# Preparing the first sequence of an attention stage earlier in the stage before it

### Which function is being tuned?

```python
x = _layernorm(x + head_mixing_attention(x))        # entmax over heads
x = _layernorm(x + stack_of_6_layers(x))            # windowed attention and gelu ffn, each with a token shift
x = _layernorm(x + rotary_attention(x))             # below
x = _layernorm(x + causal_attention_and_experts(x))

# rotary_attention, 16 heads of 8 features, 256 tokens
kv = _ln(x, kvn_w, kvn_b) @ kv_w + kv_b
k, v = split_heads(kv)
q = split_heads(_ln(x, qn_w, qn_b) @ q_w + q_b)
q, k = _rotary(q, x, rh_w, rh_b), _rotary(k, x, rh_w, rh_b)   # radius from x @ rh_w
qn, kn = _ln(q, ln_w, ln_b), _ln(k, ln_w, ln_b)
attn = softmax(einsum('bhqd,bhkd->bhqk', qn, kn) / sqrt(8))
a = einsum('bhqk,bhkd->bhqd', attn, v)
return merge_heads(a) @ out_w + out_b
```

### What was edited?

`DONE` is now half a unit behind the last `keep` of the last turn, so all steps of the preparation stand 7.5 units earlier in the lists of all engines: ahead of the last turn's softmax and product with V, its output projection and its ffn, where they stood between and behind those before. Two more steps are appended, `heads split`: VectorE splits group 0 and GpSimd group 1 of the first sequence (8 heads) in the last turn, and these two are taken out of the stage of heads. The tiles of the split, `whole` and `parts`, now lie in weight buffers of the stack that layer 5 doesn't use. GpSimd makes `top_parts`, `topT` and `chosen` in the head mixer; in the stage of heads it clears `head_k`, which VectorE did, and ScalarE fills `V_pad`, which GpSimd did.

```diff
@@ -215,6 +215,7 @@
             pool.memset(runs[:, :, 0:1], 0.0).then_inc(runs_made, 1)
             zeroed.clear(pool)
             rotary.make(pool)
+            heads_zeroed.make(pool)
             pool.wait_ge(half_made, 1)
             pool.wait_ge(*var_made(0, 1))
             pool.tensor_tensor(rstd[:], veps[:], neg_half[:, 0:TILES], ALU.pow).then_inc(rstd_made.sem, 1)
...
+    DVE_SPLITS, EARLY_SPLITS, SPLIT_STEPS, SLOTS = 1, 2, 9, 8
...
-        self.bias, self.w_rad, self.b_rad, self.w_ln = (tables[False][n] for n in ("bias", "w_rad", "b_rad", "w_ln"))
+        self.bias, self.w_rad, self.b_rad, self.w_ln, self.b_ln = (tables[False][n] for n in ("bias", "w_rad", "b_rad", "w_ln", "b_ln"))
...
+
+    def borrow(self, weights):
+
+        self.whole = weights["wv"][:, 0, 0:512].rearrange("p (g c t h d) -> p g c t h d", g=4, c=2, t=HALVES, h=4)
+        self.parts = weights["wqk"][:, 0].rearrange("p q c n -> p (q c n)").bitcast(BF16) \
+            .rearrange("p (g c t h s d) -> p g c t h s d", g=4, c=2, t=HALVES, h=4, s=self.SLOTS)
+
+    def split(self, own, i, g):
+
...
+            for c in range(2):
+                link.free(own.tensor_tensor(whole[:, g, c], t1[:].rearrange("p t (c h d) -> p t c h d", c=2, d=D)[:, :, c, group, :],
+                                            bc(bc(self.b_ln[:], 1, 4), 1, HALVES), ALU.add))
+            link.settle()
+        flat = lambda ap: ap.rearrange("p t h d -> p (t h) d")
+        link(own.tensor_scalar(whole[:, g, 0], whole[:, g, 0], 1.0 / float(D) ** 0.5, None, ALU.mult))
+        for part, times in ((0, 3), (1, 3), (2, 2)):
+            for c, slots in ((0, slice(3 * part, 3 * part + times)), (1, slice(part, SLOTS, 3))):
+                last = own.tensor_copy(parts[:, g, c].rearrange("p t h s d -> p (t h) s d")[:, :, slots, :], bc(flat(whole[:, g, c]), 2, times))
+                if part < 2:
+                    link.free(last)
+            if part < 2:
+                link.settle()
+                left = whole[:, g].rearrange("p c t h d -> p (c t h) d")
+                took = parts[:, g].rearrange("p c t h s d -> p (c t h) s d")[:, :, 4 * part, :]
+                link(own.tensor_tensor(left, left, took, ALU.subtract))
+        last.then_inc((self.dve_split if g < self.DVE_SPLITS else self.pool_split).sem, 1)
...
+    def make(self, eng):
+        chosen = self.chosen
+        eng.memset(self.top_parts[:], 0.0).then_inc(self.rows_made, 1)
+        eng.memset(self.topT[:], 0.0).then_inc(self.rows_made, 1)
+        self.k.wait(eng)
+        rows = lambda part: bc(self.k["identb"][:, 4 * part:4 * part + 4], 2, P)
+        eng.tensor_tensor(chosen[:], rows(0), rows(1), ALU.add).then_inc(self.rows_made, 1)
+        eng.wait_ge(self.rows_made, 3)
+        eng.tensor_tensor(chosen[:], chosen[:], rows(2), ALU.add).then_inc(self.rows_made, 1)
...
-        DONE = PERIOD * (TURNS - 1) + max(AT["xdone"][0] - PERIOD, AT["keep"][-1]) + 8
-        AFTER = {"whole": (0,), "wflip": (0.8,), "result": (1.2,), "x": (1.7,), "x1": (4.4,), "xh": (7.1,), "xT": (7.6,), "xTkeep": (7.7,), "rad": (8.0,),
-                 "qkv": (9.0, 10.7), "rope": (12.3, 13.3, 14.3, 15.6, 17.0), "root": (18.5,), "last": (19.5,)}
+        DONE = PERIOD * (TURNS - 1) + AT["keep"][-1] + 0.5
+        AFTER = {"whole": (0,), "wflip": (0.8,), "result": (1.2,), "x": (1.7,), "x1": (4.4,), "xh": (7.1,), "xT": (7.6,), "xTkeep": (7.7,),
+                 "rad": (8,), "qkv": (9, 10.7), "rope": (12.3, 13.3, 14.3, 15.6, 17), "root": (18.5,), "last": (19.5,), "split": (20.5, 20.6)}
         ORDER += [(DONE + at, TURNS - 1, "heads " + step, n) for step, row in AFTER.items() for n, at in enumerate(row)]
         ORDER = [s[1:] for s in sorted(ORDER)]
...
-                elif step.startswith("heads "):
+                elif step == "heads split" and n >= prep.DVE_SPLITS:
+                    if n == prep.DVE_SPLITS:
+                        prep.tables[False].wait(pool)
+                        pool.wait_ge(*prep.prep_step[False](0, prep.STEPS[False]))
+                        pool.wait_ge(*v_made(TURNS - B - 1, 4))
+                        pool.wait_ge(*proj_made(TURNS - B - 1, CHUNKS))
+                    prep.split(nc.gpsimd, 0, n)
+                elif step.startswith("heads ") and step != "heads split":
                     prep.pool(pool, 0, step[6:])
...
+                elif step == "heads split" and n < prep.DVE_SPLITS:
+                    prep.split(nc.vector, 0, n)
                 elif step == "heads result":
                     dve.wait_ge(*out_made(0, 1))
                     nc.vector.tensor_copy(X0[:, 0:HALVES, :], tr_ps[:, 0:HALVES, :]).then_inc(out_read.sem, 1)
-                elif step.startswith("heads "):
+                elif step.startswith("heads ") and step != "heads split":
...
-        whole = m.sb("whole", [G, 2, HALVES, 4, D])
-        parts = m.sb("parts", [G, 2, HALVES, 4, SLOTS, D], BF16)
+        parts = prep.parts
...
-        keys_cleared, values_cleared, rows_made = m.sem("keys_cleared"), m.sem("values_cleared"), m.sem("rows_made")
-
-        DVE_SPLITS = 1
-        SPLIT_STEPS = 9
-        (var2_made, rstd2_made, dve_split, pool_split, v_padded, qk_made, qk_kept, s_made, top_made, top_split, topT_made,
+        keys_cleared, values_cleared, rows_made = m.sem("keys_cleared"), m.sem("values_cleared"), zeroed.rows_made
+
+        DVE_SPLITS, dve_split, pool_split = prep.DVE_SPLITS, prep.dve_split, prep.pool_split
...
-        ORDER = [(i, step, n, i >= B) for _, i, step, n in ORDER if i or step not in PREPARATION]
-
-        def split_parts(own, link, i, g):
-
...
-            return last
+        ORDER = [(i, step, n, i >= B) for _, i, step, n in ORDER if i or (step not in PREPARATION and (step != "split" or n >= prep.EARLY_SPLITS))]
...
         @block.gpsimd
         def _(pool):
-            for lo, hi, value in ((0, D, 0.0), (D, D + 1, 1.0), (D + 1, HP, 0.0)):
-                pool.memset(V_pad[:, :, :, :, lo:hi], value).then_inc(values_cleared, 1)
-
-            pool.memset(top_parts[:], 0.0).then_inc(rows_made, 1)
-            pool.memset(topT[:], 0.0).then_inc(rows_made, 1)
-            rows = lambda part: bc(identb[:, 4 * part:4 * part + 4], 2, P)
-            pool.tensor_tensor(chosen[:], rows(0), rows(1), ALU.add).then_inc(rows_made, 1)
-            pool.wait_ge(rows_made, 3)
-            pool.tensor_tensor(chosen[:], chosen[:], rows(2), ALU.add).then_inc(rows_made, 1)
-            splits = [Chain(pool, pool_part, i) for i in range(TURNS)]
+            for g in range(G):
+                pool.memset(head_k[:, 4 * g:4 * g + 4, :].bitcast(F32), 0.0).then_inc(keys_cleared, 1)
...
-                    split_parts(nc.gpsimd, splits[i], i, n).then_inc(pool_split.sem, 1)
+                    prep.split(nc.gpsimd, i, n)
...
         @block.scalar
         def _(act):
+            nc.scalar.activation(V_pad[:].rearrange("p i t h d -> p (i t h) d"), bc(ident[:, 0:HP], 1, 2 * HALVES * H), ACT.Copy, scale=0.0) \
+                .then_inc(values_cleared, 1)
+            act.wait_ge(values_cleared, 1)
+            nc.scalar.activation(V_pad[:, :, :, :, D].rearrange("p i t h -> p (i t h)"), ident[:, 0:2 * HALVES * H], ACT.Copy, bias=1.0, scale=0.0) \
+                .then_inc(values_cleared, 1)
             for i, step, n, causal in ORDER:
                 if causal and step == "xTkeep":
                     tables[causal].wait(act)
@@ -1480,9 +1515,6 @@
             tt, ts, red = nc.vector.tensor_tensor, nc.vector.tensor_scalar, nc.vector.tensor_reduce
             heads = lambda ap, h: ap.rearrange("p t (h d) -> p t h d", h=h)
 
-            for g in range(G):
-                nc.vector.memset(head_k[:, 4 * g:4 * g + 4, :], 0.0).then_inc(keys_cleared, 1)
-            splits = [Chain(dve, dve_part, i) for i in range(TURNS)]
...
-                        dve.wait_ge(values_cleared, 3)
+                        dve.wait_ge(values_cleared, 2)
...
             zeroed = Zeroed(early)
+            heads_zeroed = HeadsZeroed(early, stack)
             prep = HeadPrep(nc, early, X, X0, neg_half, ident, {False: rotary})
+            prep.borrow(weights)
```

More of the change, by code:

```diff
@@ L139, in layer_norm, with head_mixer @@
     dve.wait_ge(*rstd_made(turn, 1))
-def head_mixer(nc, a, X, neg_half, first, zeroed, rotary, fetch_later):
+def head_mixer(nc, a, X, neg_half, first, zeroed, rotary, heads_zeroed, fetch_later):
     H, D = 16, 8
@@ L417, in __init__ @@
         (self.var_made, self.rstd_made, self.var0_made, self.rstd0_made, self.xh_made, self.xT_made, self.xT_kept, self.qkv_made,
-         self.qkv_kept, self.hvar_made, self.hstd_made, rot_prep, cau_prep), self.signals = m.signals(
+         self.qkv_kept, self.hvar_made, self.hstd_made, rot_prep, cau_prep, self.dve_split, self.pool_split, dve_part, pool_part), \
+            self.signals = m.signals(
             var_made=1, rstd_made=1, var0_made=1, rstd0_made=1, xh_made=1, xT_made=1, xT_kept=1, qkv_made=2, qkv_kept=2,
```

(63 more changed lines are left out.)

### What did one profiled run look like?

How to read it: one execution, slowest core, us unless ns; L and a number is a source line. 1 busy time by engine, 2 the same in 40 slices (tenths; PEclk the granted TensorE clock), 3 DMA queues, 4 the chain that set the end, 5 groups by cost and what they waited for, 6 DMA issues and landing times. The chain is left out here.

```text
span 772.7 us, 20210 instructions; the slowest of 8 cores (768.1 to 772.7 us)
## 1 busy us (share of the span) xinstructions
PE 625.2 (81%) x7800; PEld 396.3 (51%) x7800; DVE 596.9 (77%) x1266; ACT 439.2 (57%) x853; POOL 462.5 (60%) x551
## 2 busy tenths in 40 slices
PE   9206569999999999999999999966366878795994
PEld 6106236565656565665556565644233445563563
DVE  4998469999898989899898989865687666652445
ACT  2020348678687868787776878763255655562220
POOL 4910698888888897989888888921455151500000
PEclk9656779999999999999999999997669989898898
DMA  5800001010600241043006001010050000000000
GB/s 142 237 3 0 0 2 49 24 29 25 164 26 26 52 137 50 2 122 90 27 26 163 26 27 44 8 50 1 17 165 1 1 1 1 2 2 1 1 0 15
DMA packets 33682, 34.02 MB, mean 44 GB/s; under 512 B 6577, under 2 KB 26034, under 8 KB 33586
## 3 DMA queue, kind: packets, MB, share of 16 engines
q1 hardware_dynamic: 32864, 32.37, 15.2%
q10 hardware_dynamic: 722, 0.35, 0.2%
HBM read 21.44 MB, written 0.26 MB: 28 GB/s over the span
## 5 line engine op out<-in xcount | busy, mean ns | idle before, releaser
L846 POOL TENSOR_TENSOR stack_rn<-stack_ss,all_neg_half 128x8 f32<-128x8 f32 x96 | 166.1, 1735 | 17.1 <-DVE stack_ss L1081 17.1
L852 POOL TENSOR_TENSOR stack_t<-stack_qc,turned_sinq 128x256 f32<-128x256 f32 x192 | 140.6, 757 | 29.7 <-ACT stack_qc L890 28.7
L956 PE MATMUL stack_q_ps<-early_wqk,stack_XT 128*128 128x512 f32 x192 | 105.6, 636 | 7.2 <-DVE stack_qk L1100 6.6
L903 ACT COPY early_QK<-stack_tr_ps 128x512 f32<-128x512 f32 x96 | 56.9, 593 | 51.5 <-PE stack_tr_ps L968 48.2
L968 PEld LDWEIGHTS stack_tr_ps<-all_first_ident,stack_qk 128*128 128x128 f32 x384 | 45.6, 142 | 54.2 <-issue 29.5
L1081 DVE TENSOR_REDUCE stack_ss<-stack_sq 128x8 f32<-128x512 f32 x96 | 65.0, 677 | 8.8 <-ACT stack_sq L886 8.1
L968 PE MATMUL stack_tr_ps<-all_first_ident,stack_qk 128*128 128x128 f32 x384 | 60.8, 282 | 12.6 <-DVE stack_qk L1100 11.8
L886 ACT ACTIVATE stack_sq<-stack_q_ps 128x512 f32<-128x512 f32 x96 | 58.6, 611 | 6.3 <-PE stack_q_ps L956 6.3
L890 ACT COPY stack_qc<-stack_q_ps 128x512 f32<-128x512 f32 x96 | 56.1, 598 | 10.2 <-PE stack_q_ps L956 9.8
L857 POOL TENSOR_TENSOR stack_t<-stack_t 128x512 f32<-128x512 f32 x48 | 61.1, 1272 | 0.0
L916 ACT COPY early_PT<-stack_s_ps 64x512 f32<-64x512 f32 x96 | 55.7, 581 | 5.1 <-PE stack_s_ps L994 3.9
(11 more groups left out here) (327 smaller groups left out, 1527.4 us busy)
## 6 DMA issues: line engine op xcount, KB each, us to landing
stack_V<-stack_V SPq DMA_DIRECT2D x24, 384.0 KB, 3.5
early_wqk<-in_wqkv SPq DMA_DIRECT2D x12, 512.0 KB, 7.0
early_wv<-in_wqkv SPq DMA_DIRECT2D x6, 512.0 KB, 8.9
early_wo<-in_wo SPq DMA_DIRECT2D x6, 512.0 KB, 11.1
early_w<-in_w SPq DMA_DIRECT2D x6, 341.0 KB, 9.2
stack_V<-stack_V SPq DMA_DIRECT2D x24, 64.0 KB, 3.2
early_w<-in_w SPq DMA_DIRECT2D x6, 192.0 KB, 7.1
late_moe_w_g<-in_moe_w_g SPq DMA_DIRECT2D x1, 1024.0 KB, 9.7
```

What stands on the lines that cost most here:

```text
L846: pool.tensor_tensor(rn[:, n, :], ss[:, n, :], neg_half[:, 0:8], ALU.pow).then_inc(rn_made.sem, 1)
L852: last = pool.tensor_tensor(o, x, s, ALU.mult)
L903: copy(QK[:, :, 2 * g:2 * g + 2, W + t * P:W + (t + 1) * P], tr_ps[:].rearrange("p (z c) x -> p z c x", z=2)) \
L956: mm(bank(i, step, n)[:], hT(n % 2), wqk[:, p, n // 2].rearrange("p c n -> p (c n)"), start=True, stop=True) \
```

### How fast was the old version?

| | before |
|---|---|
| time, median of 3 runs | 774.56 us (774.54 to 774.79) |
| the profiled execution: its own time | 774.6 us |
| span of its slowest core (all 8: 768.1 to 772.7) | 772.7 us |
| busy: PE / DVE / ACT / POOL | 625.2 / 596.9 / 439.2 / 462.5 us |
| stretch 534 to 545 us: PE / DVE / ACT / POOL busy | 6.95 / 9.68 / 2.79 / 0.70 us |
| stretch 548 to 560 us: PE / DVE / ACT / POOL busy | 1.47 / 8.32 / 1.27 / 7.81 us |
| granted TensorE clock, 508 to 522 / 534 to 545 / 548 to 560 us | 0.96 / 0.69 / 0.65 |

### Faster or slower?

New time over old: 0.9972, so close to no change.

| | before | after |
|---|---|---|
| time, median of 10 runs each | 774.71 us | 772.75 us |
| ratio to the kernel before | | 0.9972, 95% interval 0.9960 to 0.9984 |
| the profiled execution: its own time | 774.6 us | 772.69 us |
| span of its slowest core | 772.7 us | 770.8 us |

A forecast was written before the change was run, and what follows sets the result against it. Two successive chains were taken to bound the change: the last turn up to the result's copy, then barrier to first scores. The heads' 5.2 us minus the stack's 2.3 gain 2.9: 771.6 us, range 769.3 to 774.4.

The forecast's parts named there:

- The start of the heads gives 5.2 us: From the stack's end to the heads' first scores: about 4 us instead of 9.2, a gain of 5.2 us.
- The step that laid TensorE's wait of 7.5 us ahead of the transposes to clearing and splitting alike: Start of the heads: TensorE idles 7.49 us ahead of the transposes because clearing and splitting come first.
- The last turn pays 2.3 us: Second sequence's last turn: moved preparation and splits make the stack end 2.3 us later.
- Up to the output projection's add: Last turn, up to the add behind the output projection: the sum of costs and time given back is 1 us later.
- the second norm ahead of the softmax's sums: Last turn, VectorE: the second norm, six operations, now stands before the sums and costs 1.8 us more.
- The result and first norm ahead of the softmax's shift: Last turn: VectorE's 5.12 us wait takes result's copy and first norm (2.7 us); their tail delays the shift about 1.0.
- The stretch from the last probabilities to the add: Last turn: transposes and projections ahead of the product with V add 1.2 us; the add's earlier start gives back 3.0.
- From that add to the copy: Last turn's ffn: head variance, final scaling and split cost 2.7 us; the final add, freed from the scaling, gives 1.4.
- The split lengthens the ffn chain: Last turn's ffn: the split (3.3 to 4.2 us) enters the chain with head variance and final scaling, together costing 2.7.
- Nothing else pays: Whole kernel: only the stack's 2.3 us are set against the heads' 5.2, so the whole gains 2.9 us.
- The strongest way to the other side, waits piling up on VectorE in the last turn to 7 us,: Last turn: waits in VectorE's in-order list reach 7 us, exceeding the heads' gain; then 776.4 us; chance of slower 0.08.
- the two large terms: The heads' start gains 5.2 us; the stack, through its last turn, ends 2.3 us later.

### Why was the prediction right?

The change made the kernel 0.28% faster (772.75 us against 774.71; ratio 0.9972, interval 0.9960 to 0.9984). The prediction said 771.6 us, faster, a gain of 2.9 us.

**Main cause.** The first scores of the heads come 3.9 us behind the last copy of the stack's result, where they came 9.6 us behind it (mean of eight cores): 5.7 us gained. This is the early split of the first head groups, with the preparation put early enough for it. With the two early splits alone taken out of the new kernel the distance was 7.4 us and the kernel took 776.42 us, 3.7 more than with them. With the clearing moved alone the distance also shrank only to 7.4 us and the kernel took 775.96 us, slower than before; with early splits and preparation but all the clearing at its old place the distance was 3.35 us and the kernel took 771.45 us, at least as fast as with the whole change. From the 5.7 us go 2.2 in the last turn, 1.6 in the head mixer and 0.5 behind the first score; 1.4 us are left on the mean core and 1.9 on the slowest.

Point by point:

- *The start of the heads gives 5.2 us.* Right, and small by 0.5. What was left at the barrier was as said: transposes, ScalarE's fill of `V_pad` (2.25 us from its start to its end, estimated 2.4), copies, scores.
- *The step that laid TensorE's wait of 7.5 us ahead of the transposes to clearing and splitting alike* holds for the kernel before only. Once the splits are done early, clearing can stay: VectorE and GpSimd clear beside the transposes. The fill of `V_pad` on ScalarE holds the copies back by 0.7 us (transposes done at 556.36, copies from 557.10).
- *The last turn pays 2.3 us.* Measured 2.2, but in part by luck, as its terms were off against each other. Up to the output projection's add the loss was 1.4 us, forecast 1.0. In it the second norm ahead of the softmax's sums cost 1.8, as said. The result and first norm ahead of the softmax's shift cost 0.6, forecast 1.0; they take 2.3 us themselves, not 2.7. The stretch from the last probabilities to the add shortened by 1.0, forecast 1.8: the add now starts 0.12 us behind the projection's end instead of 2.99, so 2.9 of the 3.0 us came back, and what now stands ahead of the product with V took about 1.9, forecast 1.2. From that add to the copy the loss was 0.8 us, forecast 1.3.
- *The split lengthens the ffn chain.* Wrong: without the two early splits the last turn took 46.6 us, with them 46.5. VectorE otherwise idles 4.1 us ahead of the first gelu's product, and the split takes 3.7 us. From the add to that product it is 7.9 us before, 9.6 both with the early splits and without them, and 8.0 with the preparation at its late place: what lengthens this chain by 1.8 us is the moved preparation (head variance and final scaling) alone.
- *Nothing else pays.* This is the step that failed, and the main reason why the gain was 2.0 us by the medians (1.4 on the mean core) instead of 2.9. The prediction had no term for the constants that GpSimd now makes in the head mixer. Its two 512-wide bf16 additions run beside VectorE's critical chain there: a 64-wide scaling took 0.95 instead of 0.20 us and a 1024-wide subtraction 2.76 instead of 1.88. With the constants back in the stage of heads both were at 0.20 and 1.88 on all cores, the stack began at 81.8 instead of 83.1 us, and the kernel took 771.37 us. On one core the scaling ended at 44.31 us where GpSimd's first addition ended at 44.26. The Trainium skill, "SBUF — State Buffer", section "Who interferes with whom", says that VectorE and GpSimd share one pair of SBUF ports, and that of two instructions that both need it the one that comes first holds it for its whole length; the trace agrees, with those two ends 0.05 us apart.
- *The strongest way to the other side, waits piling up on VectorE in the last turn to 7 us,* did not come. With the splits early but the preparation at its late place, the split stood ahead of the last add and the last turn took 47.9 us, 3.6 more than before. That kernel took 776.11 us, near the 776.4 of this rival, but not by its mechanism: 2.1 us of its loss lie behind the first score.

So the range held the time, and the right size of the two large terms carried it; the mixer's 1.6 us and the 0.5 us behind the first score were missed, and the larger gain at the start of the heads made up for 0.5 of these.

One thing stays open. Behind the first score nearly the same program took 212.0 us before, 212.5 after and 212.4 after without the early splits, but 214.1 us both with the clearing moved alone and with the preparation put back late. The granted clock of the first 200 us of that stretch was 0.897, 0.884, 0.883, 0.861 and 0.870 in these five. So the two kernels that lost most had the lowest clock, but what in the work before it sets the clock was not tried, and that the clock is the cause is not shown. The whole change is 3.2 and 3.4 us faster than those two kernels, and 1.6 us of that lie in this stretch.

### What carries over to other kernels?

Where a stage starts with work that only its first matmuls wait for, do that work in a wait of the stage before, and choose the wait by the in-order engine's list: the same split cost nothing ahead of the first gelu (4.1 us idle), and made the last turn 3.6 us longer ahead of the last add. Work that seems free on an idle GpSimd can be paid by what VectorE runs beside it, in whatever stage that is: 2.5 us of additions cost another stage's chain 1.6 us. After a change of several parts, take each part away once: here the clearing was moved in three pieces (the constants, `head_k`, `V_pad`), and the kernel is at least as fast with all of them undone.

### What did the runs show of the hardware?

Two instructions of VectorE met GpSimd's additions. They grew by about the same time, not by the same factor: the 0.20 us scaling by 0.75 us and the 1.88 us subtraction by 0.88 (means of eight cores). The price can fall on the other side: on two cores of other kernels with the same constants in the mixer the subtraction kept its 1.88 us, and GpSimd's addition took 2.7 us instead of 1.04.

The granted TensorE clock differed between kernels whose program is the same or nearly so from there on: over the 200 us behind the first score it was 0.861 to 0.897. The two kernels with the lowest, 0.861 and 0.870, took 2.1 us more in that stretch than the one with the highest, as much as the whole change gained. Over the first 40 us alone the clock did not sort them: at 0.74 to 0.75 the loss was 0.4, 0.5 and 2.1 us.
